# Weights and a turned copy of the context laid out in DRAM with the contracted index first

**Trace summary.** One profiled execution on the slowest core, in us unless ns is written; L12 is line 12 of the kernel. 1 busy time (PEld: TensorE's weight loads), 2 busy tenths in 40 slices (PEclk: granted clock), 3 DMA queues, 4 the chain that ended last, 5 costly groups with the idle time before them and its releaser, 6 DMA issues. The chain is left out here.

```text
span 826.6 us, 16483 instructions
## 1 busy us (share of the span) xinstructions
PE 688.4 (83%) x4695; PEld 407.1 (49%) x4695; DVE 665.1 (80%) x1666; ACT 625.5 (76%) x2104; POOL 518.7 (63%) x706
## 2 busy tenths in 40 slices
PE   2688898784676568999999999999999999965776
PEld 0234433232233245666666666666666666642342
DVE  3887756434897268999999999999999999957996
ACT  1477876543896168999999999999999999954541
POOL 2667654212565387788878887888788878602553
PEclk9999987555998689999999999999999999998996
DMA  8589889980255045977888868776978788750345
GB/s 236 127 183 175 191 181 245 223 185 4 48 97 97 18 91 113 158 140 127 136 160 134 145 123 156 141 140 126 152 141 142 129 148 142 137 93 15 66 103 124
DMA packets 352848, 109.31 MB, mean 132 GB/s; under 512 B 323668, under 2 KB 351734, under 8 KB 352758
## 3 DMA queue, kind: packets, MB, share of 16 engines
q1 hardware_dynamic: 352758, 108.27, 69.3%
HBM read 20.01 MB, written 8.39 MB: 34 GB/s over the span
## 5 line engine op out<-in xcount | busy, mean ns | idle before, releaser
L1345 ACT ACTIVATE psum<-psum,arena 128x256 f32<-128x256 f32 x256 | 136.1, 532 | 22.1 <-DVE arena L1461 22.0
L1417 DVE SCALAR_TENSOR_TENSOR arena<-psum,arena 128x256 f16<-128x256 f32 x256 | 110.9, 474 | 0.5 <-ACT arena L1362 0.5
L1362 ACT ACTIVATE arena<-psum,arena 128x256 f16<-128x256 f32 x256 | 100.5, 475 | 4.0 <-DVE arena L1430 1.2
L1507 PE MATMUL psum<-wq_t,arena 128*128 128x512 f16 x384 | 94.8, 383 | 9.0 <-DMA arena<-arena 6.7
L1299 POOL TENSOR_TENSOR arena<-arena 128x512 f32<-128x512 f32 x64 | 81.4, 1271 | 31.2 <-DVE arena L1436 31.1
L1539 PE MATMUL psum<-arena 128*128 128x512 f16 x384 | 93.1, 378 | 7.1 <-DVE arena L1444 5.2
L1529 PE MATMUL psum<-arena 128*128 128x256 f16 x768 | 96.1, 276 | 1.1 <-DMA arena<-arena 1.0
L1551 PE MATMUL psum<-wo_t,arena 128*128 128x256 f16 x768 | 94.3, 273 | 0.1
L1551 PEld LDWEIGHTS psum<-wo_t,arena 128*128 128x128 f16 x768 | 75.0, 98 | 22.7 <-DVE arena L1444 0.4
L918 ACT ACTIVATE arena<-psum 128x1024 f32<-128x1024 f32 x64 | 65.4, 1025 | 25.5 <-PE psum L1081 25.4
L1330 POOL TENSOR_TENSOR arena<-arena 128x512 f16<-128x512 f32 x64 | 69.8, 1090 | 22.3 <-DVE arena L1461 22.2
(11 more groups left out here) (174 smaller groups left out, 1651.6 us busy)
## 6 DMA issues: line engine op xcount, KB each, us to landing
split_scratch<-arena SPq DMA_DIRECT2D x48, 128.0 KB, 3.0
arena<-split_scratch SPq DMA_DIRECT2D x32, 192.0 KB, 4.5
arena<-arena SPq DMA_TRANSPOSE x272, 3.4
x_rows<-in_x SPq DMA_DIRECT2D x4, 512.0 KB, 9.9
arena<-in_ctx SPq DMA_DIRECT2D x16, 128.0 KB, 2.8
arena<-in_L_ffn_w SPq DMA_DIRECT2D x2, 1024.0 KB, 9.1
arena<-in_L_xattn_Wq SPq DMA_DIRECT2D x4, 512.0 KB, 6.4
arena<-in_L_xattn_Wo SPq DMA_DIRECT2D x4, 512.0 KB, 5.1
```

The costliest lines, as they stand in the source:

```text
L1345: last = eng.activation(s_banks(u)[:, h, :], s_banks(u)[:, h, :], ACT.Exp, bias=bias[:, u % 2, h:h + 1], scale=r_q(u)[:, h:h + 1], accum_o ...
L1362: hi = eng.activation(p_hl[:, u % 2, 0, h, :], s_banks(u)[:, h, :], ACT.Copy, scale=share[:, u % 2, h:h + 1])
L1417: last = eng.scalar_tensor_tensor(p_hl[:, u % 2, 1, h, :], s_banks(u)[:, h, :], share[:, u % 2, h:h + 1], p_hl[:, u % 2, 0, h, :], ALU.mul ...
L1507: mm = eng.matmul(Q_BANK, y_t[:, b % 2, x, k, :], c.wq_t[:, g, w, k, :], start=(n == 0), stop=(n == 5))
```

**Starting point.**

| | before |
|---|---|
| median of 3 runs (lowest to highest) | 823.03 us (822.3 to 829.13) |
| the profiled execution's own time | 828.35 us |
| its span | 826.6 us, 16483 instructions |
| TensorE matmul busy | 688.4 us (83%) |
| VectorE / ScalarE / GpSimd busy | 665.1 (80%) / 625.5 (76%) / 518.7 us (63%) |
| DMA packets | 352848, of which 323668 under 512 B |
| DMA transposes, all parts | 272 issues, 3.4 us to landing |

**Task.**

```python
x = x + L0_xattn(layernorm(x), ctx, ctx)         # x, ctx: 16 x 128 x 256 float32; 8 heads along the
                                                 # 128 positions, keys and queries L2-normalised
x = x + L0_ffn(layernorm(x), w1, w2)             # weights rounded to -1, 0, 1 (1024 x 256, 256 x 1024)
x = x + L1_xattn(layernorm(x), ctx, Wq, Wk, Wv, Wo, ...)   # 16 heads of 128, 4 key heads, rotary
x = x + L1_ffn(layernorm(x), w1, w2, w3)         # ternary weights again, inner width 704

# L0_xattn, for one batch entry and head h
qn, kn = q / norm(q), k / norm(k)
out = softmax(5.0 * qn^T kn) applied to v
# ternary weights
scale = 1.0 / clip(mean(abs(w)), 1e-5);  w = clip(round(w * scale), -1, 1) / scale
```

**Patch.**

`kernel()` now hands over every weight with the contracted index on the partitions, and for each batch entry of the context a transposed copy beside the plain one. The opening loads these, and the rounded or split weights are written straight to where the later parts read them. The DMA transposes of the context and the weights are gone from it, with the staging buffers and waits that belonged to them, and so are TensorE's transposes of context tiles and the two small TensorE operations for positions and norm rows, which come as full-width arrays. A context load is 256 KB where it was 128 KB. The second attention reads the weights in a new order within their tiles; its operations and their shapes are the same. Cut to its core:

```diff
-    yc = c.local("yc_a", [P, 4, 2, D])
+    yc = c.local("yc_a", [P, 4, 3, D])
...
-        load_ctx = lambda b: eng.dma_start(yc[:, b % 4, 0, :], ctx_in[b, :, :]).then_inc(ctx_loaded[b % 4], 16)
+        load_ctx = lambda b: eng.dma_start(yc[:, b % 4, 0:2, :].rearrange("p a n -> p (a n)"), ctx_in[b, :, :])\
+                                .then_inc(ctx_loaded[b % 4], 16)
...   # sync: context
-            b = batch(s, CTX_TURN)
-            if b is not None:
-                eng.wait_ge(S["ctx_low"], b + 1)
-                eng.dma_start_transpose(c.ctx_t[:, b, :, :].rearrange("p s (k r) -> p (s k) r", r=P),
-                                        ctx_hl[:, b % 2, :, :].rearrange("p s n -> p (s n)"))\
-                   .then_inc(ctx_turned[b % 2], 16)
...   # sync: weights
-                turn_ternary(m)
                 if m.k + 2 < len(M):
+                    eng.wait_ge(W["quant"], m.k + 1)
                     load_ternary(eng, M[m.k + 2])
...
-            if n is not None:
-                turn_part(n)
-                if n + 4 < len(PARTS):
-                    load_part(n + 4)
+            if n is not None and n + 4 < len(PARTS):
+                load_part(n + 4)
...   # scalar
         def high(n):
-            j = len(M) + n
             part_arrived(eng, n)
-            weights_turned(eng, j - 2)
-            eng.activation(as_split(n, split_halves(n)[:, 0, :]), as_turned(n, part_raw(n)), ACT.Copy, scale=W_SCALE)\
-               .then_inc(W["part_high"], 1)
+            eng.activation(PARTS[n][2](0), part_rows(n), ACT.Copy, scale=W_SCALE).then_inc(W["part_high"], 1)
...   # vector
-            for k in range(2):
-                cut = slice(512 * k, 512 * k + 512) if PARTS[n][2] == "wo" else k
-                last = eng.scalar_tensor_tensor(to[:, cut], of[:, cut], W_SCALE, less[:, cut], ALU.mult, ALU.subtract)
-            last.then_inc(W["part_low"], 1)
+            eng.scalar_tensor_tensor(PARTS[n][2](1), part_rows(n), W_SCALE, PARTS[n][2](0), ALU.mult, ALU.subtract)\
+               .then_inc(W["part_low"], 1)
...
-                eng.wait_ge(S["vt"], b + 1)
+                eng.wait_ge(ctx_loaded[b % 4], 16 * (b // 4 + 1))
...
-                eng.tensor_copy(to, VT_BANK[:, 0:D].rearrange("p (h s d) -> p h s d", s=2, d=HD))\
+                eng.tensor_copy(to, yc[:, b % 4, 0, :].rearrange("p (h s d) -> p h s d", s=2, d=HD))\
                    .then_inc(S["v_kept"], 1)
...   # tensor
-                eng.wait_ge(ctx_loaded[b % 4], 16 * (b // 4 + 1))
-                wait(eng, S["v_kept"], b)
-                wait(eng, W["mean"], vt_bank["mean"])
-                wait(eng, W["colsum"], vt_bank["colsum"])
-                for k in range(2):
-                    t = eng.transpose(VT_BANK[:, P * k:P * k + P], yc[:, b % 4, 0, P * k:P * k + P], c.ident[:, :])
-                t.then_inc(S["vt"], 1)
...   # the second attention
-                                        c.wq_t[:, g, w, k, :],
+                                        c.wq_t[:, w, k, SHARE * P * g:SHARE * P * g + SHARE * P],
```

More of the change, by code:

```diff
@@ L456, with __init__ @@
 class Ternary:
-    def __init__(self, core, name, dram, k):
+    def __init__(self, core, name, dram, outs, ins, k):
         self.name, self.dram, self.k = name, dram, k
[L462 to L465, removed]
+        self.outs, self.ins, self.chunks = outs, ins, -(-ins // P)
+        self.size = self.chunks * outs
+        self.t = core.sb("t_" + name, [P, self.chunks, outs], F16)
+        self.colsum = core.sb("cs_" + name, [P, outs], F16)
         self.mean = None
@@ L477, in opening @@
     UNITS = BATCHES * PAIRS
-    wq, wk, wv, wo = attention
-    q_norm, k_norm, pos_ctx, pos_x, inv_freq = tables
+    wq, wkv, wo = attention
+    positions_in, rows_in = tables
     ROWS, RSTD, SQUARE, TURN, CLIP, LOG, ROOT, UNIT, HIGH, LOW = 0, 1, 1, 2, 2, 3, 4, 5, 5, 6
-    CTX_HIGH, CTX_LOW, CTX_TURN, LOAD = 3, 4, 5, 6
+    CTX_HIGH, CTX_LOW, LOAD = 3, 4, 6
     STORE, GATHER, SCORE, VALUES, KEEP, DENOM, RECIP, FLIP, SPREAD, RATIO, ADD = 7, 9, 12, 13, 17, 17, 18, 18, 19, 20, 20
@@ L489, in opening @@
     c.ctx_t = c.sb("ctx_t", [P, BATCHES, 2, 2 * P], F16)
-    c.wq_t = c.sb("wq_t", [P, KV_HEADS, 2, 2, SHARE * HEAD_DIM], F16)
-    c.wkv_t = c.sb("wkv_t", [P, 2, 2, 2, KV_HEADS, HEAD_DIM], F16)
-    c.wo_t = c.sb("wo_t", [P, 2, 2, 2, HEADS // 2, P], F16)
+    c.wq_t = c.sb("wq_t", [P, 2, 2, HEADS * HEAD_DIM], F16)
+    c.wkv_t = c.sb("wkv_t", [P, 2, 2, KV_HEADS, 2, HEAD_DIM], F16)
+    c.wo_t = c.sb("wo_t", [P, 2, HEADS, D], F16)
     c.trig = c.sb("trig", [P, BATCHES, 4, HALF])
     c.norm = c.sb("norm", [P, 2, 2, HEAD_DIM])
-    M = [Ternary(c, name, dram, k) for k, (name, dram) in enumerate(ternary)]
+    M = [Ternary(c, *one, k) for k, one in enumerate(ternary)]
     c.ternary = {m.name: m for m in M}
@@ L522, in opening @@
     half_pi = c.local("half_pi", [P, 1])
[L523 to L527, removed]
+    pos_i = c.local("pos_i", [P, 2 * BATCHES], I32)
+    pos_t = c.local("pos_t", [P, 2 * BATCHES])
+    rows = c.local("rows_w", [P, 2 * HEAD_DIM + HALF])
     colsum = c.local("colsum_w", [P, len(M)])
@@ L537, in opening @@
     stored = [c.sem(f"a_stored{n}") for n in range(2)]
[L538 removed]
     S = {n: c.sem("a_" + n) for n in (
         "fills", "stats", "mean", "log_var", "rstd", "y", "sq", "lengths", "clipped", "log", "root", "unit", "high",
[L541 removed]
+        "low", "v_kept", "ctx_high", "ctx_low", "scores", "exps", "values", "kept", "turned", "shares", "shares_t", "share_rows", "placed", "spread",
         "ratio", "added")}
     score_banks = lambda v: c.psum[:, 2 * (v % 2):2 * (v % 2) + 2, :]
[L544 removed]
+    VALUE_BANK, SHARE_BANK, LEN_BANK, SUM_BANK = (c.bank(n) for n in range(4, 8))
     t_loaded = {n: c.sem("t_loaded_" + n) for n in ("pos", "rows")}
@@ L548, in opening @@
     part_loaded = [c.sem(f"w_part_loaded{k}") for k in range(4)]
[L549 to L556, removed]
+    T = {n: c.sem("t_" + n) for n in ("pos", "norm", "angle", "turns", "abs")}
+    W = {n: c.sem("w_" + n) for n in ("sums", "total", "mean", "per", "scaled", "clipped", "quant", "summed", "colsum",
+                                      "part_high", "part_low")}
+    wide = lambda v: v.rearrange("p k g d -> p (k g) d")
+    PARTS = ([(wq[:, 1024 * a:1024 * a + 1024], 512, lambda n, a=a: c.wq_t[:, n, :, 512 * a:512 * a + 512])
               for a in range(4)] +
[L558 to L561, removed]
+             [(wkv[:, 1024 * a:1024 * a + 1024], P, lambda n, a=a: wide(c.wkv_t[:, n, :, :, a, :])) for a in range(2)] +
+             [(wo[:, 1024 * a:1024 * a + 1024], D, lambda n, a=a: c.wo_t[:, n, 4 * a:4 * a + 4, :]) for a in range(4)])
     QUARTER = [(2, 3, 0, 1)[n % 4] for n in range(len(PARTS))]
@@ L566, in raw_rows, with part_rows @@
     def raw_rows(m):
[L568 to L584, removed]
+        return raw[:, m.k % 2, 0:m.size]
+    def part_rows(n):
+        return part_raw(n).rearrange("p (r d) -> p r d", d=PARTS[n][1])
     angle = c.trig[:, :, :, :].rearrange("p b (n t) f -> p (b n) t f", t=2)[:, :, 1, :]
@@ L691, in scale @@
         def scale(m, a):
-            size = m.blocks * m.ins
             if a == 0:
                 eng.wait_ge(W["per"], m.k + 1)
-            piece = raw[:, m.k % 2, 1024 * a:min(1024 * a + 1024, size)]
+            piece = raw[:, m.k % 2, 1024 * a:min(1024 * a + 1024, m.size)]
             eng.tensor_scalar(piece, piece, per[:, m.k:m.k + 1], ROUND, ALU.mult, ALU.add).then_inc(W["scaled"], 1)
-            if a and m.ins % P:
-                weights_turned(eng, m.k - 2)
-                eng.memset(turned(m)[:, m.chunks - 1, :, m.ins % P:], 0.0).then_inc(W["q_pad"], 1)
         def step(s):
@@ L711, in add_up @@
         def add_up(m):
[L712 to L717, removed]
+            eng.wait_ge(w_loaded[m.k], 16)
+            eng.tensor_reduce(colsum[:, m.k:m.k + 1], raw_rows(m), AX.X, ALU.add, apply_absolute_value=True)\
                .then_inc(W["sums"], 1)
@@ L760, in quantise @@
             eng.wait_ge(W["clipped"], m.k + 1)
[L761 to L769, removed]
+            eng.activation(m.t[:, :, :].rearrange("p k n -> p (k n)"), raw_rows(m), ACT.Copy, bias=-ROUND)\
+               .then_inc(W["quant"], 1)
         def keep_sum(n):
@@ L807, in sync @@
         load_ctx(0)
-        eng.dma_start(pos_i[0:BATCHES, :], pos_ctx).then_inc(t_loaded["pos"], 16)
-        eng.dma_start(pos_i[BATCHES:2 * BATCHES, :], pos_x).then_inc(t_loaded["pos"], 16)
-        for n, w in enumerate((q_norm, k_norm)):
-            eng.dma_start(rows[:, HEAD_DIM * n:HEAD_DIM * n + HEAD_DIM], w.rearrange("(a n) -> a n", a=1))\
-               .then_inc(t_loaded["rows"], 16)
-        eng.dma_start(rows[:, 2 * HEAD_DIM:], inv_freq).then_inc(t_loaded["rows"], 16)
+        eng.dma_start(pos_i[:, :], positions_in).then_inc(t_loaded["pos"], 16)
+        eng.dma_start(rows[:, :], rows_in).then_inc(t_loaded["rows"], 16)
         for b in range(1, 4):
@@ L848, in sync @@
```

(79 more changed lines are left out.)

87 lines of the change are left out of this document (20 added, 67 removed).

**Estimate beforehand.** The prediction took TensorE to bound the opening between 80 and 100 us. Gains of 17 to 20 us for the later units, 8 us for context transposes and 2 us for start and end gave 27 to 30 of 823 us: 795 us, range 778 to 812.

**Effect.** The kernel now needs 3.6% less time.

| | before | after |
|---|---|---|
| median (lowest to highest) | 822.66 us (820.21 to 829.13), 4 runs | 793.13 us (790.67 to 797.44), 4 runs |
| ratio, 95% interval | | 0.9635 (0.9564 to 0.9706) |
| the profiled execution, its span | 828.35, 826.6 us | 791.92, 790.2 us |
| first score matmul | 32.1 us | 26.5 us |
| last score matmul | 187.4 us | 156.6 us |

The kernel is 29.5 us faster by the medians. In the two profiles the opening is 34.3 us shorter (199.2 less 164.9), and the parts behind it take the same, to 2.1 us.

What follows compares the result with a forecast made beforehand.

Steps and rivals of the forecast that it cites:

- The second half of the opening would run at the pace of the first: Opening from about 120 us: last 24 to 28 units take 2.2 us each, not 2.9 us, gaining 17 to 20 us.
- Its cause was ScalarE's wait for the staging buffers: Opening, before the weight splits: ScalarE stands 20.7 us for DMA transposes, delaying exponentials and starving TensorE; the change removes this.
- TensorE's context transposes were worth 8 us: Opening, on TensorE: removing 7.6 us of transpose matmuls, with 4.9 us idle weight-load time around them, gains 8 us.
- The start and the end were worth 2 us: Opening's start (position and row operations) and end (waits for the last transposes): removing them gains 2 us together.
- The clock goes down as TensorE starves: Later opening: exponentials come late, TensorE starves and its clock falls to 0.50, 1.2 GHz; counted within the 17 to 20 us.
- The rival of the prediction: Early opening: less-busy TensorE's clock falls to 0.50, costing 24 us, about 845 us; chance of slower by over 1% 0.06.

**Why the prediction was nearly exact, and which of its steps were not.**

The kernel went from 822.66 to 793.13 us (ratio 0.9635, 0.9564 to 0.9706), where 795 us was predicted. The main cause is that the weights' DMA transposes left the opening. With the weights alone put back to the old layout and its transposes, the changed kernel took 816.73 us and not 798.77 us in the same set: 18 of the 24 us that all of the change gained in that set.

**The second half of the opening would run at the pace of the first: right, and of the right size.** The forecast was 17 to 20 us, for 24 to 28 units at 2.2 us and not 2.9 us. The kernel before has 24.2 us of exponentials behind 120 us, some 24 units, so by its own terms the sum gives 17 us. They came at 2.3 and 2.0 us each between 120 and 160 us (9.01 and 10.32 us of exponentials in 20 us). Putting the weights back cost 18 us in its own set, and 24 and 28 us against the ratios of the changed kernel in the two other sets, so the forecast is at the low end of what was measured, or below it.

**Its cause was ScalarE's wait for the staging buffers: only in small part.** The prediction read 20.7 us of ScalarE's idle time, all released by transposes, as what starved TensorE. With four staging buffers in place of two that wait was gone from the kernel before, and the time fell by some 5 us, from 822.05 to 816.43 us. With the whole change and 15 transposes added that no compute engine waits for, the kernel took 808.86 us, 11 to 21 us more by the ratios. So it is the transposes themselves that cost, whoever waits for them, and the traces show two ways in which they hold back the operands of the scores. One is the queue of SyncE, which issues every DMA in one fixed order: with the added transposes it spent 37.9 of 52 us in issuing ten of them, and the stores of the last four entries were issued 17.4 us in all behind their operands (13.4 us in the kernel before, 0.1 us in the changed one). The other is the load on the DMA engines. Between 120 and 140 us their share was 1.14 before and 0.72 after; between 100 and 160 us a store of scores' operands took 4.1 us to land and now takes 2.2 us, a gather 5.6 us and now 4.0 us. No run holds one of the two and removes the other, so how the cost divides between them is open. Once ScalarE didn't wait, TensorE did, for gathers, up to 4.7 us at a time: the wait that a profile names there is the one that happens to come last. The 16 smaller transposes of the context (128 KB each, where most of the weights' have 512 KB) cost nothing: put back, they gave 800.02 us beside 798.77 us, and no store was issued late behind them.

The opening's packets show how dense that load is. In the first 180 us of the changed kernel there are 24160 packets for 29.09 MB, 3152 of them under 512 B; in the first 200 us of the kernel before 67334 for 36.08 MB, 40276 under 512 B. The Trainium skill (DMA: Bandwidth & Descriptors, Specifications) gives 512 B as the least transfer at line rate. The trace agrees in direction: between 120 and 140 us, 236 GB/s kept the engines at 1.14 before, and 202 GB/s at 0.72 after.

**TensorE's context transposes were worth 8 us: wrong, about 0 was measured.** The forecast counted their 7.6 us of matmul time in full, since TensorE was the busiest engine. Put back, they left the kernel at 790.88 us, beside 798.77 us without them; both kernels have runs near 790 and near 799 us, and near each they agree to 3 us. In TensorE's order they stand right ahead of a wait for ScalarE's squares. That wait was 12.2 us without them and 6.1 us with them between 40 and 140 us, so most of their time filled a gap. A busy share of 90% doesn't make each operation part of the limit.

**The start and the end were worth 2 us: too small, the start alone brings the first score 4 to 6 us forward.** The first score matmul moved from 32.1 to 26.5 us. The removed position transpose and row matmul take 1.7 us together (0.28 and 1.41 us), but they stood first in TensorE's order and were fed by VectorE, which waited until 14.10 us for the second group of x; the first length matmul stood behind them until 16.91 us and now starts at 8.95 us. With the start put back (the operations for positions and rows, and x in its old pieces) the first score came at 32.5 us and the kernel took 803.33 us, 5 us more than the changed kernel in the upper runs of both and 2.5 us in the lower. The cost of an operation in an in-order queue is the time it holds the queue, not its own.

So the total of 795 us came out right with two errors that partly cancel, 8 us too much for TensorE's transposes and up to 3 us too little for the start, and some luck. Where the weights were put back, all of the change gained 24 us: 18 for the weights and 2.5 to 5 for the start leave next to nothing. It gained 29.5 us where it was first measured: there only one of its four runs was above 795 us, and three of four were near 799 us in the other set. The same program's median lay between 790.8 and 798.8 us in three sets, and no term of the forecast accounts for that spread.

**The clock goes down as TensorE starves: seen with the transposes, but its own share stays open.** With the weights' transposes put back the granted clock was 0.50, the 1.2 GHz level, from 160 to 180 us, behind a stretch in which TensorE was busy 15.07 of 20 us. The Trainium skill (TensorE: Matmul & The Clock Gate, Part 1) says that "the default state is throttled, and activity releases the throttle". The trace agrees: in the kernel before with four staging buffers, 132 idle matmuls put ahead of TensorE's waits for gathers held the clock at 1.00 from 80 to 160 us, where it had been 0.98 to 0.67. But 120 of them took 16.1 us between 80 and 180 us, and the kernel was slower for them (823.07 against 816.43 us, 4 us by the ratios). A busy share alone doesn't tell where the clock falls: TensorE was busy 16.3 and 16.4 of the 20 us from 120 us on, at a clock of 1.00, in two kernels of which one stayed at 1.00 for the next 20 us (all of the change) and the other fell to 0.51 (with TensorE's transposes back). How the weights' 18 us divide between late operands and the low clock that follows them isn't settled. The rival of the prediction, a TensorE with less work whose clock falls early and a time of 845 us, didn't come: in the 80 us from 40 us on the clock was 1.00, 1.00, 0.83 and 1.00.

**What to carry to other kernels.**

When a stretch shows DMA engines at a share near 1, don't price only the wait that the profile names: taking that wait away (more buffers) uncovered the next one and gave under a third of what taking the transposes away gave. Count what the load delays, every transfer in flight there, and look at the queue that issues them: how long after its operands are ready a store is issued, and what the issuing engine was held by. Large DMA transposes (512 KB) in a full stretch cost 18 us or more together, small ones (128 KB) in roomier stretches nothing, so laying operands out beforehand is worth it first for the large ones. And price a removed operation by what its engine would do instead: at the head of an in-order queue 1.7 us of work held the first score back by 4 to 6 us, ahead of a wait 7.6 us of work were free.

**What the runs showed of the hardware that was not expected.**

All of the change ran at 787.23 us with a mean granted clock of 0.962 and at 799.5 us with 0.941. Three profiles of variants near it, at spans of 797.2 to 802.8 us, show the clock at 0.51 to 0.65 between 140 and 160 us and 0.50 in the window after, where it was 0.83 and 1.00 in two profiles at spans near 790 us. With the context's DMA transposes back that goes with 148.2 us from first score to second part, with all of the change it was 136.5 and 138.4 us. A third profile of all of the change itself, in its run of 799.99 us, has 0.63, 0.50 and 147.9 us, so the variants are not the cause. A fall of the clock near the opening's end goes with some 10 us here, as much as many a change brings; what decides it from run to run no experiment here shows.

TensorE can be counted busy for 18.00 of 20 us at a granted clock of 0.50: the busy share says nothing of the pace. Between 80 and 180 us the same value matmuls had a mean of 476 ns where the clock fell from 0.98 to 0.67 by 160 us, and 416 ns where it held 1.00 to there.

The issue of a DMA isn't always short: SyncE was held 0.5 us by most of its plain ones, 1.2 us by a 128 KB transpose, 2.0 us by a 512 KB transpose at a DMA share of 0.73, and 3.5 to 5.3 us by the same one at 1.13.
